# PE transposes rewritten as ordinary matmuls in the passes of a four-layer decoder

## What was changed

The ten calls of `nc.tensor.transpose` that the diff lists become `nc.tensor.matmul` with the same output, the same tile as stationary operand and the identity as moving operand, with start and stop set. The transposes of the probabilities (L511), those of bfloat16 tiles (L1184) and those of the setup and of the experts stay as they are. Nothing else changes: waits, signals, buffers and the order of the instructions are the same.

```diff
--- before.py
+++ after.py
...
             pe.wait_ge(S["n_normed"], self.at("n_normed", t + 1))
-            mm = nc.tensor.transpose(st.ps[:, 3, t * 128:(t + 1) * 128], self.x_tok[:, t], self.P.col("ident"))
+            mm = nc.tensor.matmul(st.ps[:, 3, t * 128:(t + 1) * 128], self.x_tok[:, t], self.P.col("ident"), start=True, stop=True)
         mm.then_inc(S["n_turned"], 1)
...
             for t in range(TILES):
-                mm = nc.tensor.transpose(ps[:, T, t * 128:(t + 1) * 128], att[:, t], P.col("ident"))
+                mm = nc.tensor.matmul(ps[:, T, t * 128:(t + 1) * 128], att[:, t], P.col("ident"), start=True, stop=True)
             mm.then_inc(S["att_turned"], 1)
...
         for t in range(TILES):
-            mm = nc.tensor.transpose(ps[:, 0, t * 128:(t + 1) * 128], att[:, t], P.col("ident"))
+            mm = nc.tensor.matmul(ps[:, 0, t * 128:(t + 1) * 128], att[:, t], P.col("ident"), start=True, stop=True)
         mm.then_inc(S["att_turned"], 1)
...
         for t in range(TILES):
-            mm = nc.tensor.transpose(ps[:, 2, t * 128:(t + 1) * 128], self.ctx_feat[:, t * 128:(t + 1) * 128],
-                                     P.col("ident"))
+            mm = nc.tensor.matmul(ps[:, 2, t * 128:(t + 1) * 128], self.ctx_feat[:, t * 128:(t + 1) * 128],
+                                     P.col("ident"), start=True, stop=True)
         mm.then_inc(S["ctx_turned"], 1)
...
         for t in range(TILES):
-            mm = nc.tensor.transpose(ps[0:NE8, 3, t * 128:(t + 1) * 128], eq[:, 2, t], P.col("ident"))
+            mm = nc.tensor.matmul(ps[0:NE8, 3, t * 128:(t + 1) * 128], eq[:, 2, t], P.col("ident"), start=True, stop=True)
         mm.then_inc(S["turned"], 1)
...
         for t in range(TILES):
-            mm = nc.tensor.transpose(ps[:, 2, t * 128:(t + 1) * 128], state[:, t * 128:(t + 1) * 128], P.col("ident"))
+            mm = nc.tensor.matmul(ps[:, 2, t * 128:(t + 1) * 128], state[:, t * 128:(t + 1) * 128], P.col("ident"), start=True, stop=True)
         mm.then_inc(S["turned"], 1)
...
         for t in range(TILES):
-            mm = nc.tensor.transpose(ps[:, 0, t * 128:(t + 1) * 128], xq[:, t], P.col("ident"))
+            mm = nc.tensor.matmul(ps[:, 0, t * 128:(t + 1) * 128], xq[:, t], P.col("ident"), start=True, stop=True)
         mm.then_inc(S["turned"], 1)
...
             for j in range(4):
-                mm = nc.tensor.transpose(ps[:, t % 2, 128 * j:128 * j + 128], conv[:, j, t * 128:(t + 1) * 128],
-                                         P.col("ident"))
+                mm = nc.tensor.matmul(ps[:, t % 2, 128 * j:128 * j + 128], conv[:, j, t * 128:(t + 1) * 128],
+                                         P.col("ident"), start=True, stop=True)
             mm.then_inc(S["wide"], 1)
...
         for t in range(TILES):
-            mm = nc.tensor.transpose(ps[:, 3, t * 128:(t + 1) * 128], xq[:, t * 128:(t + 1) * 128], P.col("ident"))
+            mm = nc.tensor.matmul(ps[:, 3, t * 128:(t + 1) * 128], xq[:, t * 128:(t + 1) * 128], P.col("ident"), start=True, stop=True)
         mm.then_inc(S["turned"], 1)
...
                 w = min(128, I2 - 128 * j)
-                mm = nc.tensor.transpose(ps[0:w, 0, 128 * j:128 * j + 128], hq[:, t, 128 * j:128 * j + w],
-                                         P.col("ident"))
+                mm = nc.tensor.matmul(ps[0:w, 0, 128 * j:128 * j + 128], hq[:, t, 128 * j:128 * j + w],
+                                         P.col("ident"), start=True, stop=True)
             mm.then_inc(S["att_turned"], 1)
...
```

## The program it belongs to

```python
x = _layernorm(x + _L0_attn_ref(x, ...))        # causal attention, 16 heads of 8, rotary
x = _layernorm(x + _L0_xattn_ref(x, ctx, ...))  # quaternion attention through a Fourier filter
x = _layernorm(x + _L0_ffn_ref(x, ...))         # 8 small experts, routed
x = _layernorm(x + _L1_attn_ref(x, L1_attn_W_hg))   # gated scan
x = _layernorm(x + _L1_xattn_ref(x, ctx, mask, ...))  # attention with masked keys
x = _layernorm(x + _L1_ffn_ref(x, ...))         # quantised, with a depthwise convolution
x = _layernorm(x + _L2_attn_ref(x, ...))        # RWKV recurrence
x = _layernorm(x + _L2_xattn_ref(x, ctx, ctx, ...))   # sigmoid attention
x = _layernorm(x + _L2_ffn_ref(x, ...))         # gated, weights and inputs rounded to 4 bits
x = _layernorm(x + _L3_attn_ref(x, ...))        # causal attention with an output projection
x = _layernorm(x + _L3_xattn_ref(x, ctx, ctx, ...))   # attention
x = _layernorm(x + _L3_ffn_ref(x, routers, W1, W2))   # 4 rounds of one of 16 experts per token
return x
```

## Where the time went without the edit

| | before |
|---|---|
| median of 3 runs | 1602.45 us (1597.6 to 1603.31) |
| the profiled execution | 1597.43 us, span 1595.6 us |
| PE busy | 1195.3 us, 75% of the span |
| PEld (weight loads) busy | 869.6 us, 54% |
| DVE busy | 829.4 us, 52% |
| ACT busy | 642.9 us, 40% |
| POOL busy | 231.2 us, 14% |
| mean granted TensorE clock | 0.784 of full speed |

### Profiler output for the unedited kernel

How to read it: one execution, slowest core, us unless ns; L and a number is a source line. 1 busy time by engine, 2 the same in 40 slices (tenths; PEclk the granted TensorE clock), 3 DMA queues, 4 the chain that set the end, 5 groups by cost and what they waited for, 6 DMA issues and landing times. The chain is left out here.

```text
span 1595.6 us, 26075 instructions
## 1 busy us (share of the span) xinstructions
PE 1195.3 (75%) x9501; PEld 869.6 (54%) x9501; DVE 829.4 (52%) x2415; ACT 642.9 (40%) x1189; POOL 231.2 (14%) x394
## 2 busy tenths in 40 slices
PE   5888688665777988876887576778886868868692
PEld 2545454333544655553554244545566867767592
DVE  5753747684446545545476745465542342433423
ACT  3232155334342534312354353145432645535372
POOL 1000100000000010000000000000011452434343
PEclk8577688765777978857697676589975998979796
DMA  9991000000000000000000000000002626355372
GB/s 352 378 390 52 1 1 1 1 1 1 1 1 1 1 8 3 6 0 1 0 1 1 0 1 1 1 1 2 1 8 74 180 62 198 102 155 144 97 218 71
DMA packets 67436, 100.49 MB, mean 63 GB/s; under 512 B 8747, under 2 KB 30763, under 8 KB 66926
## 3 DMA queue, kind: packets, MB, share of 16 engines
q1 hardware_dynamic: 59662, 87.96, 17.3%
q0 software_dynamic: 4480, 9.30, 1.7%
q10 hardware_dynamic: 3168, 1.57, 0.3%
HBM read 54.38 MB, written 44.41 MB: 62 GB/s over the span
## 5 line engine op out<-in xcount | busy, mean ns | idle before, releaser
L384 POOL TENSOR_SCALAR var<-moments 128x4 f32<-128x4 f32 x44 | 11.2, 255 | 1081.0 <-DVE moments L372 1081.0
L594 DVE TENSOR_REDUCE arena<-ps 128x8 f32<-128x512 f32 x128 | 87.7, 685 | 119.1 <-PE ps L492 115.9
L1901 PE MATMUL ps<-e_w,e_h_t 128*128 128x144 f32 (+1 forms) x992 | 145.1, 292 | 0.0
L665 ACT ACTIVATE arena<-arena 128x512 f32<-128x512 f32 x128 | 80.6, 631 | 156.3 <-DVE arena L597 153.1
L1885 PE MATMUL ps<-e_x_t,e_w 128*128 128x128 f32 x992 | 137.7, 284 | 0.0
L2141 DVE COPY e_x_t<-ps 128x128 f32<-128x128 f32 x124 | 36.1, 291 | 185.3 <-PE ps L1877 180.2
L1901 PEld LDWEIGHTS ps<-e_w,e_h_t 128*128 128x128 f32 x992 | 130.6, 196 | 0.2
L1885 PEld LDWEIGHTS ps<-e_x_t,e_w 128*128 128x128 f32 x992 | 128.2, 201 | 0.4
L1959 ACT ACTIVATE e_h_t<-ps 128x512 f32<-128x512 f32 x124 | 74.0, 597 | 98.7 <-PE ps L1885 96.7
L524 PE MATMUL ps<-v_pairs,arena 128*64 128x18 f32 x2048 | 91.4, 225 | 29.1 <-DVE arena L608 23.7
L524 PEld LDWEIGHTS ps<-v_pairs,arena 128*64 128x64 f32 x2048 | 79.6, 154 | 54.3 <-issue 50.0
(11 more groups left out here) (433 smaller groups left out, 2308.4 us busy)
## 6 DMA issues: line engine op xcount, KB each, us to landing
rows<-zero SPq DMA_DIRECT2D x128, 260.0 KB, 8.0
e_w<-in_w SPq DMA_DIRECT2D x124, 256.0 KB
e_x<-rows SPq DMA_DIRECT2D x124, 65.0 KB
w_exp<-in_w SPq DMA_DIRECT2D x1, 4096.0 KB, 19.7
rows<-e_y,e_place POOLq DMA_INDIRECT x93
w_exp<-in_cols SPq DMA_DIRECT2D x1, 1328.0 KB, 13.1
w_exp<-in_cols SPq DMA_DIRECT2D x1, 1152.0 KB, 8.4
xt_all<-in_xt SPq DMA_DIRECT2D x4, 256.0 KB
```

Of the source, the lines that this page charges most:

```text
L594: own.after(nc.vector.tensor_reduce(mx[:, n % 2], sc, AX.X, ALU.max))
L665: nc.scalar.activation(prob[:, n % 2], prob[:, n % 2], ACT.Exp, scale=scale).then_inc(S["expd"], 1)
L1901: mm = nc.tensor.matmul(ps[:, Y + s % 2, first:NE + D], self.h_t[:, s % 3, 128 * j:128 * j + 128], self.w2[:, s % 4, j, first:], start=(j ...
```

## On the chip

Change in run time: +1.4%.

The changed kernel takes 1619.7 us (median of 9 runs) beside 1597.72 us for the kernel before: a ratio of 1.0135, with a 95% interval of 1.0109 to 1.016, or +21.6 us (1.35% of 1597.72 us). The forecast was 1622 us.

The account below looks back on a forecast made before the run. The prediction took TensorE's own time in the passes, busy about 80 of 100 us, as what the change touches. It summed 1602 + 43 (added records on the path) - 23 (clock) = 1622 us, range 1570 to 1660.

Parts of the forecast that it names:

- The price of a record: On TensorE, 416 added records at 0.16 us each, with half of them at either clock, cost 67 us in all.
- What lies off the path: At L396 one more record per tile hides partly behind the next tile's wait; two thirds, 43 us, stay as cost.
- The clock: In the passes, ordinary matmuls may hold the granted clock up better than transposes did, giving 23 us back.
- The way to the other side: In the passes, doubled work brings the higher clock sooner: 90 us saved, 43 paid, about 1556 us; chance of faster 0.29.

## Afterwards

### Why the prediction was right in its sum and wrong in part of its reasons

The kernel became 21.6 us slower (ratio 1.0135), where 20 us were forecast (1602 to 1622 us). That the two are so near is in part luck: the added work was priced 7 us too high and the hidden part 13 us too high, which act against each other, and the clock's term was near for a reason that does not hold.

- **The main cause.** A float32 transpose is one record of TensorE, and an ordinary float32 matmul of the same shape is two. 416 turnings got a second record, and the passes, in which TensorE sets much of the pace, pay for it. TensorE's work grew by 46.0 us of full clock, which at the clock of before is 59.6 us. Of these, 11.0 us fell into time in which TensorE had been idle, and a higher granted clock gave 24.8 us back. What is left, 23.8 us, is by how much the passes grew (1118.97 to 1142.80 us). The second record alone does not fix what is left: added as 416 more transposes, the same number of records was paid back in full by the clock (1604.65 beside 1605.33 us).
- **The price of a record** was forecast as 0.16 us, 67 us in all, from four transposes at half and at full clock, with half of them at either. It came to 59.6 / 416 = 0.143 us. The step was right and the size an eighth too high, as TensorE worked at a mean of 0.772 of full speed before, where half of the records at either clock amount to 0.67.
- **What lies off the path** was forecast as one third, 24 us, hidden in the waits of the Norm stages for the scaled tiles. It was 11.0 us, and mostly not there. TensorE's wait for those tiles fell only from 64.2 to 62.2 us. Thirteen groups of four turnings wait for over 1 us each, 59.2 us in all before and 59.3 us after. In 11 of them the clock was at half in the kernel before, and there the four turnings took mostly 2.08 us instead of 1.24. Behind six of them the next matmul followed the whole 0.83 us later; behind four it was another such group with a wait of its own and followed 0.37 or 0.54 us later; in the eleventh the clock rose within the group. The step that failed is this one: the place was wrong, and less than half of the size came. Where else the 11.0 us lie was not traced.
- **The clock** was forecast to give back 23 us and gave 24.8. But the reason, that ordinary matmuls may hold the clock up better than transposes do, is refuted. A run of 96 transposes after a long idle time brought the clock from half to full by itself, and later transposes kept it there. With each of the 416 transposes issued twice, and no matmul put in, the mean clock rose from 0.777 to 0.806. More work of either kind can raise the clock, and whether it does depends on where it stands, as the next item shows. The Trainium skill, "TensorE: Matmul & The Clock Gate" (Part 4), says that the full clock does not engage for transposes, as they do not count as busy in the same way; here they did engage it, so for float32 transposes the measurement decides.
- **The way to the other side** (doubled work brings the higher clock sooner and makes the kernel faster, 1556 us) does exist, but only in part of the kernel, and no kernel tried came out faster beyond the noise. With only the 176 turnings of the Norm stages changed the kernel took 1605.16 us beside 1605.33, at a mean clock of 0.789 against 0.777: their records are paid for by the clock. With only the other 240 changed it took 1633.41 us (+1.73%), at a mean clock of 0.780 against 0.777: there almost nothing is given back.
- **Not all is the second record.** Issued twice as transposes, the same 416 turnings cost nothing (1604.65 beside 1605.33 us), and the 240 outside Norm cost 0.94% and not 1.73%. The changed kernel itself, run again in the same comparison as these 240, had a ratio of 1.0121, so the gap is not one of chip or hour. Part of this gap is that eight records of ordinary matmuls are slower than eight of transposes at the same clock, 2.01 against 1.90 us at half and 1.09 against 1.02 us at full, over 108 groups an estimate of some 9 us (108 x 0.09). The longer weight loads (median 192 ns against 142) go with that; that they are its cause was not tried alone. In the traces much of the rest is the clock in one stretch that comes twice, where the sigmoid attention of one stream runs beside the 4-bit stage of the other: 44 us where the clock rose within it (three of four times with doubled transposes) and 52.5 to 52.9 us where it did not (six of six times with ordinary matmuls), with as many records. Each such rise is worth 8.8 us. These two parts are sizes from traces of one execution each and no closed sum: for the 240 they come to more than the 12.7 us (0.79%) by which the two kinds differ over all runs. Why the clock did not rise there stays open. In a stream without waits, with the share of turnings raised in four steps, both kinds stayed at half or rose in the same steps when they came in at half clock, so nothing was found that makes one kind raise the clock sooner. Doubled transposes that came in at full clock kept it (1.00 over 13.80 us) in a stream in which they had not risen from half; ordinary matmuls were not seen in that place, so a difference in what keeps the clock is not ruled out. A small shift in time at a stretch that stands on the edge would fit too, and was not shown.
- The Trainium skill, "Perfetto Trace Analysis" (Optimizing Tensor Performance, Transposes), advises to use the transpose for a logical transposition rather than a standard matmul. This kernel agrees: as ordinary matmuls they cost 1.35%.

### What to carry to other kernels

Count the records: where a float32 transpose is written as a matmul, TensorE has two records in place of one. Here TensorE was busy for 76% of the passes, and that was a loss except where the clock returned it. When TensorE alternates between its two clock levels, price added work at the mean clock of the stretch and then look for the clock itself to change; judge such a change by the mean granted clock over all runs, as one trace shows rises and falls that another does not. Do not take a wait ahead of a group for room to hide work in: the 13 long waits of the Norm groups stayed as long as they were, and the added records came behind them. Try the places of a change one by one: here the 176 turnings of the Norm stages cost nothing and the other 240 all of it, through the clock and not through waits.

### What the runs showed of the hardware that was not expected

- Transposes alone raised the granted clock and kept it: half up to 1602 us, full from there to the end of the trace, through 192 more transposes.
- More work can take no time at all: 416 more transposes, 44.5 us of work at full clock if each is 107 ns, left the time where it was (1.0001), with the mean clock up from 0.777 to 0.806.
- The time of one kernel tends to follow its mean clock from run to run. In 19 runs of the kernel before the clock lay between 0.772 and 0.786 and the time between 1596.15 and 1613.99 us, the slower ones at the lower clock (correlation -0.80); in 10 runs with all 416 transposes doubled it was -0.90. In 8 more runs of the kernel before, with the clock within 0.774 to 0.781, nothing of this shows (-0.16).
- One stretch has two lengths, 44 and 52.5 us, for as many records, by whether the clock rises within it.
- The clock a stream runs at can depend on the clock it came in with. Eight units of four doubled transposes and 24 small records took 25.00 us at 0.50 when they came in at half, and 13.80 us at 1.00 when they came in at full.
